# Nucleus search of a graph network: three secant evaluations, two of them on ScalarE one group ahead, and ten exponential buffers

**Trace summary.** One profiled execution on the slowest core, in us unless ns is written; L12 is line 12 of the kernel. 1 busy time (PEld: TensorE's weight loads), 2 busy tenths in 40 slices (PEclk: granted clock), 3 DMA queues, 4 the chain that ended last, 5 costly groups with the idle time before them and its releaser, 6 DMA issues.

```text
span 1371.5 us, 12064 instructions
## 1 busy us (share of the span) xinstructions
PE 848.2 (62%) x3816; PEld 525.8 (38%) x3816; DVE 1046.4 (76%) x2078; ACT 591.6 (43%) x672; POOL 40.0 (3%) x57
## 2 busy tenths in 40 slices
PE   2679867929994999843245371648423617174798
PEld 1223455415442444431044260636202516163754
DVE  7789997075777566749999999992899999999620
ACT  3600011025855655524646565523545656551510
POOL 0000000004700000000000000000000000000000
PEclk9989988967997899975578595879755958667899
DMA  6855200083022121110000000000000000020711
GB/s 237 307 222 210 82 0 32 0 332 158 1 88 108 64 92 57 65 62 0 0 1 1 0 1 1 1 1 4 0 0 0 1 1 1 0 92 31 275 63 31
DMA packets 18824, 90.01 MB, mean 66 GB/s; under 512 B 2544, under 2 KB 7888, under 8 KB 8400
## 3 DMA queue, kind: packets, MB, share of 16 engines
q1 hardware_dynamic: 18768, 89.34, 17.1%
HBM read 71.51 MB, written 17.83 MB: 65 GB/s over the span
## 4 chain that ended last, share of the span: by engine, by line
DVE 58%; PE 23%; ACT 6%; issue 5%; DVEq 4%; DMA 4%; SPq 0%; ACTq 0%
DVE matrix_parts L1389 13%; DVE matrix_parts L1479 6%; DVE matrix_parts L1466 5%; DVE matrix_parts L1311 4%; PE ps L830 4%; PE ps L1007 4%; DVE matrix_parts L1530 4%; PE ps L637 3%; DVE s L1150 3%; PE ps L894 2%; DVE matrix_parts L1154 2%; DMA arena<-in_adj 2%; DVE arena L1104 2%; PE ps L779 1%; PE ps L884 1%
## 5 line engine op out<-in xcount | busy, mean ns | idle before, releaser
L884 PE MATMUL ps<-ident,matrix_parts 128*128 128x128 f32 x512 | 81.7, 328 | 238.2 <-DVE matrix_parts L1530 177.8
L1389 DVE SCALAR_TENSOR_TENSOR matrix_parts<-matrix_parts 128x2048 f16<-128x2048 f32 x78 | 179.3, 2349 | 2.2
L884 PEld LDWEIGHTS ps<-ident,matrix_parts 128*128 128x128 f32 x512 | 73.6, 172 | 255.6 <-issue 135.8
L527 ACT ACTIVATE matrix_parts<-ps 128x2048 f32<-128x2048 f32 x32 | 60.1, 1877 | 168.7 <-PE ps L884 168.6
L865 PE MATMUL ps<-s 64*128 64x512 f32 x256 | 80.1, 756 | 81.2 <-ACT matrix_parts L518 75.7
L545 ACT ACTIVATE matrix_parts<-matrix_parts 128x2048 f16<-128x2048 f32 x50 | 100.1, 2001 | 56.6 <-DVE matrix_parts L1378 33.2
L402 ACT ACTIVATE arena<-ps 128x512 f32<-128x512 f32 (+3 forms) x24 | 22.5, 953 | 191.3 <-PE ps L680 93.3
L518 ACT ACTIVATE matrix_parts<-ps,matrix_parts 128x2048 f32<-128x2048 f32 x32 | 62.9, 1966 | 88.0 <-DVE matrix_parts L1311 87.4
L637 PE MATMUL ps<-matrix_parts,s 128*128 (+1 forms) x372 | 88.0, 395 | 20.4 <-DVE matrix_parts L1154 15.5
L547 ACT ACTIVATE matrix_parts<-matrix_parts 128x2048 f16<-128x2048 f32 x50 | 99.4, 1987 | 0.0
L1311 DVE TENSOR_REDUCE matrix_parts<-ps 128x1 f32<-128x2048 f32 x32 | 72.9, 2287 | 32.8 <-PE ps L865 32.6
(11 more groups left out here) (297 smaller groups left out, 1564.8 us busy)
## 6 DMA issues: line engine op xcount, KB each, us to landing
arena<-in_adj SPq DMA_DIRECT2D x32, 1024.0 KB, 4.8
matrix_parts<-in_adjT SPq DMA_DIRECT2D x16, 1024.0 KB, 7.2
matrix_parts<-layer_weights SPq DMA_DIRECT2D x16, 1024.0 KB, 5.0
layer_weights<-arena SPq DMA_DIRECT2D x11, 1024.0 KB, 3.8
layer_weights<-zb SPq DMA_DIRECT2D x5, 1024.0 KB, 3.8
arena<-in_W SPq DMA_DIRECT2D x1, 1024.0 KB, 4.8
out<-zb SPq DMA_DIRECT2D x4, 256.0 KB, 2.8
pb<-in_W_inT SPq DMA_DIRECT2D x2, 128.0 KB, 5.2
```

The source lines that it names most:

```text
L884: mm = nc.tensor.transpose(ps[:, o:o + P], ebuf[:, g % 2, u, j * P:(j + 1) * P], ident[:, :])
L1389: v.scalar_tensor_tensor(out=unread[u], in0=e, scalar=cand_f[p][:, u:u + 1], in1=e, op0=ALU.is_gt, op1=ALU.mult, accum_out=mass[p][:, u:u ...
```

**Timings so far.**

| | before |
|---|---|
| median of three runs | 1372.83 us (1371.75 to 1374.1) |
| the profiled execution's own time | 1373.62 us |
| its span | 1371.5 us |
| VectorE (DVE) busy | 1046.4 us, 76% |
| TensorE matmul (PE) busy | 848.2 us, 62% |
| ScalarE (ACT) busy | 591.6 us, 43% |
| granted TensorE clock, mean of the span | 0.822 of full speed |
| chain of work that ended last | DVE 58%, PE 23%, ACT 6%, issue 5%, DVEq 4%, DMA 4% |

**Computes.**

```python
q = X @ W1.T @ W2.T
k = X @ W3.T
logits = q @ k.T / TAU
probs = jax.nn.softmax(logits, axis=-1)
idx = jnp.argsort(-probs, axis=-1)
sp = jnp.take_along_axis(probs, idx, axis=-1)
cs = jnp.cumsum(sp, axis=-1)
keep_sorted = cs - sp < TOP_P                 # TOP_P = 0.9
mask = zeros.at[rows, idx].set(keep_sorted)
A = probs * mask
A / jnp.maximum(A.sum(-1, keepdims=True), 1e-12)
...
for n in range(STEPS):                        # STEPS = 2
    A = _top_p_attention(Xa, W1, W2, W3)
    Xf = R @ Xf
    Xa = A @ Xa
    Z = Z + Xf @ U1[n].T + Xa @ U2[n].T
```

**Patch.** The search keeps three evaluations, moved by a secant step on the low sum (the values at or below the candidate) in place of a bracketed one. For groups after a step's first, two of the three are done by ScalarE alone; in a step's first group, ScalarE takes two of four tiles of the first evaluation. Exponentials go round in ten buffers (the two new ones were `xfT` and `rawT`), row maxima and row sums in three sets. The window has 24 values. The loop in `general` is written out per tile. ScalarE and TensorE get new program orders.

```diff
-EVALS = 4
-EARLY = 1
+EVALS = 3
+EARLY = 2
-WIN = 16
+WIN = 24
+AIMS = ((6.0, 6.0, 8.0), (2.0, 8.0, 9.0))
+HEAD = 2
...
-        ebuf = att[:, 0:2 * GRP * N].rearrange("p (g u n) -> p g u n", g=2, u=GRP)
+        slots = [att[:, i * N:(i + 1) * N] for i in range(2 * GRP)] + [xfT, rawT]
+        def e_at(st, g, u):
+            return slots[(st * NB + g * GRP + u) % len(slots)]
...
-        last_at = (NB - 1, 0, 1, 2, 3, 10, 11, 12, 4, 5, 6, 7, 8, 9, 13, 14)
+        last_at = (NB - 1, 2, 3, 4, 5, 6, 7, 10, 11, 12, 0, 1, 8, 9, 13, 14)
...
+        def rounds(g):
+            return EVALS - (EARLY if g else 1)
...
                 def exps(g, u):
                     n = st * NB + g * GRP + u
                     act.wait_ge(sg("rowmax"), n + 1)
-                    if g >= 2:
-                        act.wait_ge(sg("a_turned"), n - 2 * GRP + 1)
+                    if n >= len(slots):
+                        act.wait_ge(sg("a_turned"), n - len(slots) + 1)
+                    elif n >= 2 * GRP:
+                        act.wait_ge(sg("zxf2"), 1)
...
                 for g in range(NG):            # ScalarE
-                    if g >= 1:
-                        turned(g - 1, 0)
-                        if g + 1 < NG:
-                            exps(g + 1, 0)
-                    for k in range(EVALS - early(g)):
-                        evaluate(g, k + early(g))
-                        if g == 0:
-                            exps(1, k)
-                            continue
-                        mixed(g - 1, k)
-                        turned(g - 1, k + 1)
-                        if g + 1 < NG:
-                            exps(g + 1, k + 1)
-                    if g >= 1:
-                        mixed(g - 1, GRP - 1)
-                    if g + 1 < NG:
-                        for k in range(EARLY):
-                            evaluate_early(g + 1, k)
+                    follows, next_too = g + 1 < NG, g + 2 < NG
+                    if g == 0:
+                        for u in range(HEAD, GRP):
+                            evaluate_early(0, 0, u)
+                        exps(1, 0)
+                        evaluate(0, 1)
+                        exps(1, 1)
+                        evaluate(0, 2)
+                        exps(1, 2)
+                        exps(1, 3)
+                        for u in range(GRP):
+                            evaluate_early(1, 0, u)
+                        evaluate_early(1, 1, 0)
+                        exps(2, 0)
+                        evaluate_early(1, 1, 1)
+                        evaluate_early(1, 1, 2)
+                        exps(2, 1)
+                        evaluate_early(1, 1, 3)
+                        continue
+                    turned(g - 1, 0)
+                    if follows:
+                        exps(g + 1, 2)
+                    evaluate(g, EVALS - 1)
+                    mixed(g - 1, 0)
+                    turned(g - 1, 1)
+                    if follows:
+                        exps(g + 1, 3)
+                        evaluate_early(g + 1, 0, 0)
+                    mixed(g - 1, 1)
+                    if follows:
+                        evaluate_early(g + 1, 0, 1)
+                    turned(g - 1, 2)
+                    if follows:
+                        evaluate_early(g + 1, 0, 2)
+                        evaluate_early(g + 1, 0, 3)
+                    mixed(g - 1, 2)
+                    turned(g - 1, 3)
+                    if follows:
+                        evaluate_early(g + 1, 1, 0)
+                    if next_too:
+                        exps(g + 2, 0)
+                    if follows:
+                        evaluate_early(g + 1, 1, 1)
+                    mixed(g - 1, 3)
+                    if follows:
+                        evaluate_early(g + 1, 1, 2)
+                    if next_too:
+                        exps(g + 2, 1)
+                    if follows:
+                        evaluate_early(g + 1, 1, 3)
...
-                logits(2, 0)                   # TensorE
+                for u in range(2):
+                    logits(2, u)
                 for g in range(1, NG):
                     turn_a(g - 1, 0)
+                    if g + 1 < NG:
+                        logits(g + 1, 2)
+                    mix_a(g - 1, 0)
+                    if g + 1 < NG:
+                        logits(g + 1, 3)
                     for u in range(1, GRP):
-                        mix_a(g - 1, u - 1)
-                        if g + 1 < NG:
-                            logits(g + 1, u)
                         turn_a(g - 1, u)
-                    mix_a(g - 1, GRP - 1)
+                        mix_a(g - 1, u)
                     if g + 2 < NG:
                         logits(g + 2, 0)
+                        logits(g + 2, 1)
...
+            def update(st, p, k):              # VectorE
+                lo, to, t = low[p], low_goal[p], cand_f[p]
+                v.tensor_tensor(num, to, lo, ALU.subtract)
+                v.tensor_tensor(den, to, lo, ALU.add)
+                if k:
+                    v.tensor_tensor(both_q, lo, low_last[p], ALU.subtract)
+                    v.tensor_tensor(part, lo, low_last[p], ALU.add)
+                dve.drain()
+                v.reciprocal(inv_b, den)
+                if k:
+                    v.tensor_tensor(both_q, both_q, move[p], ALU.mult)
+                    v.tensor_tensor(part, part, move[p], ALU.mult)
+                    dve.drain()
+                    v.tensor_scalar(both_q, both_q, TINY, None, ALU.max)
+                    v.tensor_tensor(part, part, move[p], ALU.mult)
+                    v.tensor_tensor(num, num, inv_b, ALU.mult)
+                    dve.drain()
+                v.reciprocal(inv_a, both_q)
+                dve.drain()
+                v.tensor_tensor(part, part if k else lo, inv_a, ALU.mult)
+                if k == 0:
+                    v.tensor_tensor(num, num, inv_b, ALU.mult)
+                dve.drain()
+                if k:
+                    v.scalar_tensor_tensor(out=part, in0=slope[p], scalar=SLOPE_MAX[st][k], in1=part,
+                                           op0=ALU.mult, op1=ALU.min)
+                    dve.drain()
+                    v.scalar_tensor_tensor(out=slope[p], in0=slope[p], scalar=SLOPE_MIN[st][k], in1=part,
+                                           op0=ALU.mult, op1=ALU.max)
+                else:
+                    v.tensor_scalar(slope[p], part, -2.0 / CURVE[st], 1.0 / CURVE[st], ALU.mult, ALU.add)
+                    v.tensor_copy(low_last[p], lo)
+                dve.drain()
+                v.tensor_tensor(move[p], num, slope[p], ALU.mult)
+                if k:
+                    v.tensor_copy(low_last[p], lo)
+                dve.drain()
+                v.tensor_scalar(move[p], move[p], STEP_MAX, -STEP_MAX, ALU.min, ALU.max)
+                dve.drain()
+                v.tensor_scalar(den, move[p], -1.0, 1.0, ALU.mult, ALU.add)
+                v.scalar_tensor_tensor(out=num, in0=move[p], scalar=1.0, in1=t, op0=ALU.add, op1=ALU.mult)
+                dve.drain()
+                v.reciprocal(inv_b, den)
+                dve.drain()
+                ins = v.tensor_tensor(t, num, inv_b, ALU.mult)
+                if k < EVALS - 1:
+                    ins.then_inc(sg("candidate"), 1)
+                dve.drain()
+                if k < EVALS - 1:
+                    aim(st, p, k + 1)
...
+            def evaluate_first(st):
+                for u in range(HEAD):
+                    low_sum(st, 0, u)          # one full-row sum on VectorE
+                for u in range(HEAD):          # and one full-row count
+                    e = e_at(st, 0, u)
+                    v.scalar_tensor_tensor(out=unread[HEAD + u], in0=e, scalar=cand_f[0][:, u:u + 1], in1=e,
+                                           op0=ALU.is_le, op1=ALU.is_gt, accum_out=part[:, u:u + 1])
+                row_max(st, 1, 0)
...
+                dve.wait_ge(sg("act_sums"), sums_before(st, 0))
+                scalar_lows(0, range(HEAD, GRP))
+                update(st, 0, 0)
...
             def search(st, g):
                 if g == 0:
                     begin(st, g)
+                    evaluate_first(st)
+                for i in range(rounds(g)):
...
+                    if 0 < g < NG - 1:
+                        row_max(st, g + 1, 2)
+                    evaluate(st, g, i, ((g + 1, 3) if g else (1, i + 1)) if g + 1 < NG else None)
...
+                if 0 < g < NG - 1:
+                    begin(st, g + 1)
                 low_part(0)
                 for u in range(GRP):
                     if u + 1 < GRP:
                         low_part(u + 1)
-                    if u == 0 and g + 1 < NG:
-                        begin(st, g + 1)
+                    if u == 0 and g == 0:
+                        row_max(st, 1, 3)
+                    if u == 1 and g == 0:
+                        begin(st, 1)
...
+                if g + 1 < NG:
```

(190 more changed lines are left out.)

19 lines of the change are left out of this document (4 added, 15 removed).

**Effect.** The edit saved 2.4% of the run time.

The changed kernel takes 1338.99 us (median of four runs, 1337.57 to 1340.21), beside 1372.29 us for the kernel before: a ratio of 0.9757 with a 95% interval of 0.9743 to 0.9772, or 33 us faster. The profiled executions took 1338.39 us after and 1373.62 us before; their spans are 1335.9 and 1371.5 us, 35.6 us apart.

The account below looks back on a forecast made before the run. VectorE was taken to set the time in both attention steps: 94 - 18 - 22 + 7 = 61 us net, less 30 us of losses, with some given back, left about 33 us. Predicted 1337 us, range 1306 to 1362.

Parts of the forecast that it names:

- The sums removed: VectorE in the attention steps: full-row evaluations fall from 78 to 38, at 2.35 us each, 94 us less.
- The larger window: VectorE: one more MATCH_REPLACE8 round for each of 32 tiles, 16 us, and about 2 us for wider scans.
- The secant update: VectorE's small operations: about 12 us per group for three, against 9 for four, 22 us more over eight groups.
- The shorter start of a group: VectorE at each group's start: a shorter begin returns 7 us.
- The net: VectorE's work over both attention steps: 94 - 18 - 22 + 7 = 61 us less.
- The loss to waits: First, second and last group of each step: 5 us lost in each, 15 per step, 30 us in all.
- The last groups: Each step's last group: TensorE still at the previous group when the masks are done, 5 us lost.
- waits that vanish: Existing waits that the change removes, giving back some of the loss; no size of their own.
- The way to slower: ScalarE, behind TensorE's transposes, delivers each of 12 early evaluations over 6 us late: costs 72 us, near 1384 us; slower 0.09.

**Why the prediction was right, and which terms were off.**

Forecast was 1337 us, with 61 us of net work off VectorE and 25 us of it lost again (30 us to new waits, less some that vanish). Measured are 1339 us. The main cause is as forecast: VectorE sets the time of both attention steps (4.3 us of waits in 618.6 us), and 40 of its 78 full-row threshold sums of 2.35 us go away, 22 since three evaluations do for four and 18 since ScalarE, which had room, takes a second evaluation one group ahead. With those 18 alone put back on VectorE the kernel took 1372 us, a ratio of 0.9977 to the kernel before. So the other 22 only pay for what the three-point search costs (a net of 0.2%), and the gain stands on the move to ScalarE. What that move would give with four evaluations was not run.

- The sums removed, 94 us. The count is right, 78 to 38. In a row they start 2.28 us apart, since the 0.08 us read of the accumulator overlaps the next sum, so 40 of them are 91 us.
- The larger window, 18 us. With that alone the kernel before was 17 us slower (12 to 21 by the interval), of which 14.7 us is in the groups. It lies on the path in full, and is a little cheaper than the sum of durations.
- The secant update, mis-sized: 22 us more, 12 us per group against 9. The new size was right: from the first operation to the next piece of work it takes 3.1 to 3.6 us for the first evaluation, 4.1 to 4.5 us for the second and 4.0 to 4.3 us for the last, 11.8 us per group in the mean. The old one was set too low: it took 2.6 us a time, 10.6 us per group. So the update costs 10 us more.
- The shorter start of a group, 7 us. No row had been given for it. It takes 1.0 us in place of 1.5 us, 4.4 us in all.
- The net, 61 us. By these terms it is 91 - 14.7 - 9.8 + 4.4 = 71 us. The trace agrees: the eight groups take 618.6 us before and 578.8 us after, and less VectorE's waits in them of over 0.6 us each (4.3 and 35.5 us) they got 71 us shorter, 614.3 to 543.3 us.
- The loss to waits, 30 us with a few given back. The places were right in two of three. In each step's first group VectorE waits 6.1 us for ScalarE's 16 us evaluation, where 5 us had been taken. That the group gets longer was said as well; of its 9 us only the wait is lost, the rest is work that the new order puts there (a row maximum of 2.3 us from the third group and an early update of 3.4 us, against two sums less). In the second groups it waits 8.0 and 8.5 us for the logits behind the last product; 5 us had been taken here too. With those logits made ahead of the last transposes the kernel took 1320 us, and both waits were gone. The last groups were set too high: their loss shows only as 2.3 us more at the masks of the second step, 2.8 us between the steps and 0.9 us behind them, 6 us in place of 10. What the last two come from was not tried.
- The arithmetic of the forecast does not close. Three us more for each of eight groups are 24 us, and it took 22; 61 less 30 leaves 31 us, and it wrote 33; and from 1372.8 to 1337 us 36 us have to come off. The difference was put on waits that vanish, without a row, and none did: the groups had 4.3 us of such waits before, all ahead of the masks, and the changed kernel has 6.8 us there.
- The way to slower, ScalarE late by over 6 us at each of 12 early evaluations, came in at two of the twelve, with 6.1 us each.

That the expected time was met within 2 us is luck, since two errors cancel: VectorE's work fell by 71 us and not 61, and 71 - 36 = 35 us went to waits and not 25.

For the size of the wait in the second group the trace shows two things. One is that ScalarE runs its queue in order, and TensorE's chain of transposes and products passes through it twice per tile. One tile's transposes end at 742.1 us, and the copy of them starts at 743.9 us, when a pair of 4 us has ended; the product that the scaled output waits for ends at 751.3 us, the output starts at 753.8 us, behind two more such pairs, and the next transposes at 754.3 us. The Trainium skill, in "PSUM — Partial Sum Buffer", section "Engine vs sequencer instructions", calls ScalarE's queue a strict FIFO; the trace agrees, with these 1.8 and 2.5 us.

The other is TensorE's clock on the same chain. Behind 3.0 us without work the next transposes ran at a granted clock of 0.58 in 3.3 us, and the last product at 0.69 in 5.5 us. With the logits made ahead of these transposes they followed 1.0 us of idle time, and both ran at 1.00, in 1.9 and 3.8 us. So some 3 us of the wait are clock. No run put ScalarE's short operations ahead of its long ones, so what the order on ScalarE is worth by itself is argued from the trace and not shown.

**What to carry to other kernels.**

When work moves from a full engine to one with room, count what the move takes off the full engine, and then walk the program order of the one that gets it: each short copy that a third engine waits for now stands behind the new long operations, and the end of that third engine's chain comes back to the full one as a wait. Here ScalarE's busy share went from 43% to 48%, which says nothing of it, while 28.7 us came back in four waits. The repair that paid was on the third engine: 18 us for making one set of logits per step earlier in TensorE's order.

Filling a wait with other work of the same engine can fail when what is put off starts work elsewhere. With the update put behind the selection to fill the 6.1 us wait, the kernel took 1341.7 us and was no faster: ScalarE then idled 7.5 us for the candidate that this update makes, and VectorE's wait came back as one of 9.3 us for logits.

**What the runs showed of the hardware.**

The same set of four logits matmuls (eight records in the trace) took 2.0 us or 3.8 us. TensorE in the changed kernel, in four stretches around the logits that the second group waits for (us, busy us with its records, granted clock, DMA share, GB/s):

```profile
759.83:764.90 5.07, 5.07 (x32) 0.66 0.00 0
764.90:766.90 2.00, 1.99 (x9) 1.00 0.00 0
767.00:771.40 4.40, 0.00 (x0) 0.92 0.00 0
771.40:775.20 3.80, 3.78 (x8) 0.50 0.00 0
```

The first row is the last product but for its first 0.3 us. Right behind it the logits ran at a granted clock of 1.00 (2.4 GHz) in 1.99 us, and behind 4.5 us without work at 0.50 (1.2 GHz) in 3.78 us. The Trainium skill, in "TensorE: Matmul & The Clock Gate", section "What's actually happening", describes a gate with just these two levels; the rows agree. Over the whole kernel a record of these matmuls got slower with the change, from 756 to 920 ns in the mean, while the idle time ahead of them went from 81 to 169 us, 163.5 us of it behind a wait for ScalarE's exponential. That the idle time is the cause is read from rows like these; it was not tried by itself.

An order on TensorE can change the clock as well as the wait. The last transposes and the last product of that group in the changed kernel, then the same two with one set of logits put ahead of them:

```profile
754.26:757.54 3.28, 3.28 (x16) 0.58 0.02 5
...
759.51:764.98 5.47, 5.47 (x34) 0.69 0.00 0
```

```profile
754.39:756.33 1.94, 1.94 (x16) 1.00 0.03 8
758.29:762.13 3.84, 3.84 (x32) 1.00 0.00 2
```

Those logits took 1.99 us and filled a gap, and the two pieces of work behind them took 3.0 us less. In the second step the same transposes and product took 3.36 and 5.47 us, and 1.94 and 3.84 us with the logits ahead.
